# A two-layer graph kernel: transfers moved to SyncE, a GpSimd chunk held behind a sieve, the start and the end rearranged

## What was changed

Three transfers of the first step that ScalarE issued (store of the attended tile, load of the next `s_tile`, store of the query) are issued by SyncE. In the first step GpSimd's chunk 1 of the low part waits until VectorE has made the first half of the next tile's sieve; VectorE masks the second half of the row first and waits for the transposed low part only before the other half. The subtraction from the row's maximum is a tensor_scalar instead of a tensor_tensor. At the start the first adjacency tile waits for the fourth group of `x` and the second for the sixth, and TensorE and VectorE wait for the weights later. Transfers of the 127-row last tile are split into 112 and 15 rows. At the end GpSimd only centres and scales by gamma; VectorE adds beta to the first layer's output, takes the inverse deviations at once and finishes 25 tiles with one instruction each.

```diff
-PIECES = ((0, 6), (6, 12), (13, 19), (19, 25), (12, 13))
+PIECES = ((0, 7), (7, 13), (13, 19), (19, 25))
+SPREAD = TAIL - TAIL % 16
...
-            sp.dma_start(xcur[0:TAIL, NT - 1, :], x[(NT - 1) * P:N, :]).then_inc(x_in[NTEAM - 1], DMA)
+            for r0, r1 in ((0, SPREAD), (SPREAD, TAIL)):
+                sp.dma_start(xcur[r0:r1, NT - 1, :], x[(NT - 1) * P + r0:(NT - 1) * P + r1, :]).then_inc(x_in[NTEAM - 1], DMA)
...
+            def store_attended(t):
+                sp.wait_ge(xa_ready[0], t + 3)
+                sp.dma_start(xa_dram[tile_of(t // 2, t % 2)], ht[t % 2][:, :]).then_inc(xa_stored[0][t % 2], DMA)
+            def store_query(t):
+                b = t % 2
+                sp.wait_ge(qk_out, t + 2)
+                sp.dma_start(q_dram[1, tile_of(t // 2, b)], q_stage[DA * (1 - b):DA * (2 - b), :]).then_inc(q_stored[1], DMA)
+            def load_s(t):
+                sp.wait_ge(s_done[0], t + 1)
+                sp.dma_start(flat(s_tile[t % 2][:, :, :]), s_dram[tile_of(t // 2, t % 2)]).then_inc(s_in[0][t % 2], DMA)
...
                 sp.dma_start_transpose(turned_hi[:, :, :], natural_hi[:, :]).then_inc(hi_turned, DMA)
+                if t > 0:
+                    store_attended(t - 1)
+                if t + 2 < NT:
+                    load_s(t + 2)
...
-                sp.wait_ge(lo_made, t + 1)
+                sp.wait_ge(lo_made, t + 2)
                 sp.dma_start_transpose(turned_lo[:, :, :], natural_lo[:, :]).then_inc(lo_turned, DMA)
                 if t + 1 < NT:
                     move_flags(t + 1)
                 if t > 0:
+                    store_query(t - 1)
                     store_y(t - 1)
...
-            sp.dma_start(out[(NT - 1) * P:N, :], y_all[0:TAIL, NT - 1, :]).then_inc(out_done, DMA)
-            sp.wait_ge(out_done, DMA * (len(PIECES) + 1))
+            for r0, r1 in ((0, SPREAD), (SPREAD, TAIL)):
+                sp.dma_start(out[(NT - 1) * P + r0:(NT - 1) * P + r1, :], y_all[r0:r1, NT - 1, :]).then_inc(out_done, DMA)
+            sp.wait_ge(out_done, DMA * (len(PIECES) + 2))
...
-            pool.wait_ge(x_in[NTEAM - 2], DMA)
             for t in range(2):
+                pool.wait_ge(x_in[(NTEAM // 2, NTEAM - 2)[t]], DMA)
                 load_adj(t, 0, t)
...
                     if c % 2 == 0:
                         pool.wait_ge(hi_made, t * 2 + c // 2 + 1)
+                    if c == 1 and not is_last(t):
+                        pool.wait_ge(sieves, t + 2)
                     last = G.tensor_tensor(natural_lo[:, cols], window[:, cols], natural_hi[:, cols], ALU.subtract)
...
-            def normalise_result(t, m, b):
-                y, column = tile3(y_all, tile_of(m, b)), bass.ds(tile_of(m, b), 1)
+            def centre_result(t, m, b):
                 pool.wait_ge(y_moments, t + 1)
-                G.tensor_tensor(y, y, mean[:, column].broadcast_to([P, D]), ALU.add)
-                G.tensor_tensor(rstd[:, column], var[:, column], share, ALU.mult)
+                y = tile3(y_all, tile_of(m, b))
+                G.tensor_tensor(y, y, mean[:, bass.ds(tile_of(m, b), 1)].broadcast_to([P, D]), ALU.add)
                 pool.drain()
-                G.tensor_tensor(rstd[:, column], rstd[:, column], least_var, ALU.add)
-                pool.drain()
-                G.tensor_tensor(rstd[:, column], rstd[:, column], minus_half, ALU.pow)
-                pool.drain()
-                G.tensor_tensor(y, y, rstd[:, column].broadcast_to([P, D]), ALU.mult)
-                pool.drain()
-                G.tensor_tensor(y, y, gamma_sb, ALU.mult)
-                pool.drain()
-                G.tensor_tensor(y, y, beta_sb, ALU.add).then_inc(y_centred, 1)
+                G.tensor_tensor(y, y, gamma_sb, ALU.mult).then_inc(y_centred, 1)
...
-                        store_attended(*before)
...
-                    if more:
-                        act.wait_ge(s_done[0], t + 3)
-                        act.dma_start(flat(s_tile[b][:, :, :]), dram_tile(s_dram, tile_of(m + 1, b))).then_inc(s_in[0][b], DMA)
...
-                        store_query(*before)
...
-                        A.activation(y_sum[:, :], least_var, ACT.Sqrt)
+                        act.wait_ge(var_ready, 1)
+                        A.activation(rstd[:, 0:NT - 1], rstd[:, 0:NT - 1], ACT.Sqrt).then_inc(std_ready, 1)
...
             pe.wait_ge(consts_ready, 1)
-            pe.wait_ge(weights_in, DMA * 5)
...
             def multiply_weights():
+                pe.wait_ge(weights_in, DMA * 5)
...
             dve.wait_ge(consts_ready, 1)
-            dve.wait_ge(weights_in, DMA * 5)
...
             add_columns(at(0, 0))
+            dve.wait_ge(weights_in, DMA * 5)
...
-                    V.tensor_tensor(below_max(b), offsets[:, :], top.broadcast_to([P, 2]), ALU.subtract).then_inc(
-                        logits_copied[0], 1)
+                    V.tensor_scalar(below_max(b), offsets[:, :], top, None, ALU.subtract).then_inc(logits_copied[0], 1)
...
+                            last = V.scalar_tensor_tensor(out=sieve[:, 0:c1 - c0], in0=exps(b, c0, c1), scalar=cut, in1=exps(b, c0, c1),
+                                                          op0=ALU.is_lt, op1=ALU.mult, accum_out=sieved[:, h:h + 1])
+                            if told and h == 0:
+                                last.then_inc(sieves, 1)
...
-                        dve.wait_ge(lo_turned, t * DMA + DMA)
-                        take_above(b, False, 0, N // 2)
+                        dve.wait_ge(lo_made, t + 1)
+                        take_above(b, False, N // 2, N)
...
-                    take_above(b, s == 1, 0 if s == 1 else N // 2, N)
+                    if s == 0:
+                        dve.wait_ge(lo_turned, t * DMA + DMA)
+                    take_above(b, s == 1, 0, N if s == 1 else N // 2)
...
-            dve.wait_ge(y_centred, NT - 2)
+            dve.wait_ge(gamma_in, DMA * 2)
+            for home, n in x1_homes:
+                V.tensor_tensor(home, home, over_tiles(beta_sb, n), ALU.add)
+            dve.wait_ge(y_moments, NT - 1)
+            V.tensor_scalar(rstd[:, 0:NT - 1], var[:, 0:NT - 1], 1.0 / D, EPS, ALU.mult, ALU.add).then_inc(var_ready, 1)
+            dve.wait_ge(std_ready, 1)
+            V.reciprocal(rstd[:, 0:NT - 1], rstd[:, 0:NT - 1])
+            dve.drain()
+            dve.wait_ge(y_centred, NT - 1)
+            def finish(t):
+                return V.scalar_tensor_tensor(out=y_all[:, t, :], in0=y_all[:, t, :], scalar=rstd[:, t:t + 1], in1=x1_tiles[t],
+                                              op0=ALU.mult, op1=ALU.add)
             for t0, t1 in PIECES:
-                if t1 == HALF_T:
-                    V.tensor_tensor(x1_tiles[NT - 1], x1_tiles[NT - 1], beta_sb, ALU.add)
-                    dve.wait_ge(y_centred, NT - 1)
...
+                for t in range(t0, t1):
+                    last = finish(t)
                 last.then_inc(y_norm, 1)
```

More of the change, by code:

```diff
@@ L236, in graph_layers @@
         mass = prefix[:, 0:1]
-        row_powers = sb("row_powers", [P, 5])
-        share = row_powers[:, 4:5]
-        minus_half = row_powers[:, 3:4]
+        row_powers = sb("row_powers", [P, 3])
         least_var = row_powers[:, 2:3]
@@ L355, in graph_layers @@
         y_added = sem("y_added")
+        sieves = sem("sieves")
         last_turned = sem("last_turned")
@@ L387, in graph_layers @@
             (y_added, 1),
+            (lo_made, 1),
         ]
@@ L608, in _ @@
             G.memset(power[:, :], -1.0)
-            G.memset(minus_half, -0.5)
-            G.memset(share, 1.0 / D)
             G.memset(least_var, EPS)
@@ L775, in results @@
                 if not (isinstance(t, int) and t == 0):
-                    normalise_result(t - 1, m - 1 + b, 1 - b)
+                    centre_result(t - 1, m - 1 + b, 1 - b)
                 if not is_last(t):
@@ L1092, in _ @@
                     skewed_loop(act, step)
-            act.wait_ge(var_ready, 1)
+            act.wait_ge(var_ready, 2)
             A.activation(rstd[:, NT - 1:NT], rstd[:, NT - 1:NT], ACT.Sqrt).then_inc(std_ready, 1)
@@ L1400, in input_moments @@
             def input_moments(g):
-                dve.wait_ge(x_in[g], DMA * (2 if g == NTEAM - 1 else 1))
+                dve.wait_ge(x_in[g], DMA * (3 if g == NTEAM - 1 else 1))
                 moments_of(xcur, g).then_inc(moments_x, 1)
@@ L1662, in _, with rank @@
                 past, taken, junk = [lists[s][:, k * MOST:k * MOST + picks] for k in range(3)]
-                def rank(b):
+                def rank(b, told=False):
                     if s == 0:
                         for h, (c0, c1) in enumerate(((0, HALF), (HALF, N))):
-                            V.scalar_tensor_tensor(out=sieve[:, 0:c1 - c0], in0=exps(b, c0, c1), scalar=cut, in1=exps(b, c0, c1),
-                                                   op0=ALU.is_lt, op1=ALU.mult, accum_out=sieved[:, h:h + 1])
```

(26 more changed lines are left out.)

## The program it belongs to

```python
h = relu(layernorm(x))
x = x + A @ (h @ W + b) / colsum(A)[:, None]        # first layer
X = relu(layernorm(x))                              # second layer, two steps
S = adj + I;  Rf = S / rowsum(S);  Rb = S / colsum(S)[:, None]
Xf = Xb = Xa = X;  Z = 0
for s in range(2):
    logits = Xa @ W1 @ W2 @ (Xa @ W3).T
    A = softmax(logits where the largest probabilities first reach 0.9, else -inf)
    Xf = Rf @ Xf;  Xb = Rb @ Xb;  Xa = A @ Xa
    Z = Z + Xf @ U1[s] + Xb @ U2[s] + Xa @ U3[s]
out = x + layernorm(X + Z) * gamma + beta
```

## The kernel as it stood

| what | value |
|---|---|
| median of 3 runs | 1990.7 us (1989.97 to 1991.85) |
| profiled execution, own time | 1992.01 us |
| its span | 1990.0 us |
| PE busy | 1771.0 us, 89% |
| DVE busy | 1628.5 us, 82% |
| ACT busy | 1384.8 us, 70% |
| POOL busy | 712.7 us, 36% |
| mean granted TensorE clock | 0.96 |
| first step, 385 to 878 us: PE, DVE, ACT, POOL busy | 471.49, 447.87, 437.86, 210.34 us |
| second step, 1000 to 1900 us: PE, DVE, ACT, POOL busy | 837.40, 788.85, 651.02, 363.59 us |

### Its profile

How to read it: one execution, slowest core, us unless ns; L and a number is a source line. 1 busy time by engine, 2 the same in 40 slices (tenths; PEclk the granted TensorE clock), 3 DMA queues, 4 the chain that set the end, 5 groups by cost and what they waited for, 6 DMA issues and landing times.

```text
span 1990.0 us, 37779 instructions
## 1 busy us (share of the span) xinstructions
PE 1771.0 (89%) x11610; PEld 1303.4 (65%) x11610; DVE 1628.5 (82%) x3914; ACT 1384.8 (70%) x2278; POOL 712.7 (36%) x1260
## 2 busy tenths in 40 slices
PE   3999964899999999994876799999999999999997
PEld 3888832677777777773664466666657666666665
DVE  5444466899999999998874899999999999999995
ACT  5222266788888898884734768787878787777862
POOL 4000131244444444442332243434443445344451
PEclk9999986899999999997888899999999999999999
DMA  7899721444444444442434010101010101010104
GB/s 173 194 204 203 195 101 46 107 118 106 111 111 107 115 111 108 114 115 61 95 81 140 22 39 25 38 25 38 25 38 25 38 25 38 25 38 25 36 23 143
DMA packets 235395, 168.28 MB, mean 85 GB/s; under 512 B 188499, under 2 KB 220625, under 8 KB 235216
## 3 DMA queue, kind: packets, MB, share of 16 engines
q1 hardware_dynamic: 221312, 117.44, 21.7%
q0 software_dynamic: 3744, 22.14, 7.2%
q10 hardware_dynamic: 10288, 28.12, 4.2%
HBM read 107.99 MB, written 37.49 MB: 73 GB/s over the span
## 4 chain that ended last, share of the span: by engine, by line
issue 29%; DVE 23%; PE 17%; POOLq 12%; DVEq 8%; POOL 5%; ACT 3%; DMA 2%; ACTq 0%
DVE probs_t L1668 8%; DVE stats L1675 5%; POOLq L742 3%; PE lg L1224 2%; DMA probs_t<-row_scalars 2%; PE bank L1155 2%; PE bank L1154 2%; PE bank L1138 2%; POOL parts L750 2%; PE lg L1155 2%; PE lg L1154 2%; POOLq L740 2%; DVEq L1868 1%; DVE sorted_e L1694 1%; PE bank L1259 1%
## 5 line engine op out<-in xcount | busy, mean ns | idle before, releaser
L1247 PE MATMUL bank<-both,s_tile 128*128 128x512 f16 x1352 | 302.9, 381 | 16.6 <-issue 16.6
L1321 PE MATMUL bank<-xcur,probs_t 128*128 128x256 f32 x1352 | 296.1, 379 | 0.0
L1224 PE MATMUL lg<-k_t,q_tile 64*128 64x512 f32 (+1 forms) x820 | 193.7, 575 | 94.4 <-DVE expo L1562 87.5
L1321 PEld LDWEIGHTS bank<-xcur,probs_t 128*128 128x128 f32 x1352 | 254.9, 190 | 33.6
L670 POOL TENSOR_TENSOR window<-window,probs_t 128x832 f16<-128x832 f32 x104 | 215.1, 2069 | 81.2 <-ACT probs_t L974 68.7
L1562 DVE TENSOR_SCALAR_CACHE_REDUCE expo<-lg 128x1024 f32 (+1 forms) x208 | 206.9, 1023 | 45.0 <-PE lg L1224 28.3
L1247 PEld LDWEIGHTS bank<-both,s_tile 128*128 128x128 bf16 x1352 | 132.9, 98 | 166.9 <-issue 20.4
L1224 PEld LDWEIGHTS lg<-k_t,q_tile 64*128 64x128 f32 x820 | 70.1, 194 | 178.2 <-DVE expo L1562 120.6
L904 ACT ACTIVATE expo<-expo,below_max 128x3327 f32<-128x3327 f32 x52 | 159.6, 3069 | 24.6 <-DVE below_max L1573 21.8
L1049 ACT ACTIVATE probs_t<-bank 128x512 f32<-128x512 f32 (+1 forms) x182 | 95.0, 565 | 113.6 <-PE bank L1310 112.4
L1668 DVE SCALAR_TENSOR_TENSOR probs_t<-expo,mine 128x1664 f32 (+3 forms) x54 | 157.0, 2908 | 8.4 <-issue 8.0
(11 more groups left out here) (315 smaller groups left out, 3639.2 us busy)
## 6 DMA issues: line engine op xcount, KB each, us to landing
s_tile<-s_scratch SPq DMA_DIRECT2D x28, 832.0 KB, 4.5
expo<-in_adj POOLq DMA_DIRECT2D x25, 831.8 KB, 9.0
s_tile<-s_scratch ACTq DMA_DIRECT2D x24, 832.0 KB, 4.5
s_scratch<-s_tile SPq DMA_DIRECT2D x14, 832.0 KB, 9.2
s_scratch<-probs_t SPq DMA_DIRECT2D x6, 832.0 KB, 9.3
s_scratch<-window SPq DMA_DIRECT2D x6, 832.0 KB, 9.6
q_tile<-q_scratch SPq DMA_DIRECT2D x104, 32.0 KB, 2.1
xa_scratch<-ht ACTq DMA_DIRECT2D x26, 128.0 KB, 2.1
```

Source lines behind the costliest of these rows:

```text
L1224: last = T.matmul(lg[c % 2][:, h * CHUNK:h * CHUNK + w], q_tile[b][DA * h:DA * (h + 1), :], k_all[DA * h:DA * (h + 1), s, c0:c0 + w], star ...
L1247: last = T.matmul(s_ps[:, 0:width], s_tile[b][:, k, :], moving, start=(k == 0 and part == 0), stop=(k == NT - 1 and part == 1))
L1321: last = T.matmul(kept_ps[1][:, 0:D], probs_t[:, k * P:(k + 1) * P], xcur[:, k, :], start=(k == 0), stop=(k == NT - 1))
```

## On the chip

The edit saved 2.2% of the run time.

| | before | changed |
|---|---|---|
| median of 4 runs | 1990.6 us (1989.97 to 1991.85) | 1948.57 us (1946.9 to 1949.61) |
| ratio | | 0.9784, 95% interval 0.9771 to 0.9796 |
| span of the profiled execution | 1990.0 us | 1945.2 us |
| its own time | 1992.01 us | 1946.9 us |

What follows compares the result with a forecast made beforehand. The prediction took VectorE to set the first step's 26.0 us a tile, with TensorE a floor close under it. Savings of 22 (first step), 5 (start), 4 (end) and 3 us (second step) took 1990.7 to 1956.7 us, range 1942 to 1978.

Steps and rivals of the forecast that it cites:

- The sieves: First step, VectorE: first sieve falls to 1.95 us, second rises to about 3.4, together 6.10 down to about 5.35 us.
- the maximum's subtraction: First step, VectorE: the 549 ns subtraction from the row's maximum loses perhaps 0.3 us a tile.
- ScalarE loses three DMA issues, so it does not become the limit.: First step: ScalarE, busy 23.07 of 26.00 us a tile, is relieved of three issues and does not set the period.
- The low halves reach TensorE barely in time.: First step: low halves arrive just in time for TensorE, so 0.9 us a tile is counted instead of about 1.05.
- The path to a slower kernel that the forecast named: First step: low half lands 2 us late every tile, period 27 us, about 2003 us; chance of slower 0.04.
- Size of the first step: First step: 0.9 us saved a tile over 24 tiles, 22 us in all.
- The start: Kernel start: TensorE, waiting for the last weight until 27.37 us, begins about 5 us sooner, in a stage it bounds.
- The end: Kernel end: the last 127-row store, spread evenly, lands about 4 us sooner.
- The second step: Second step: GpSimd does less per tile and gets less in VectorE's way, perhaps 3 us in all, an estimate.

## Review

### Why the prediction was right, and where its steps were not

The forecast was 1957 us with a range of 1942 to 1978; measured were 1948.57. The main cause is the first step: 28.1 of the 44.8 us between the profiled executions. VectorE no longer waits inside its first sieve for GpSimd (3.41 to 1.95 us a tile), ScalarE no longer spends time on issuing transfers, and the load of the next adjacency tile is through before the transpose that TensorE waits for. There two parts of the change work only together. With GpSimd's chunk held behind the sieve alone, the kernel before took 2011.43 us; with the three transfers moved to SyncE alone, 1993.89; the changed kernel with the transfers given back to ScalarE took 1989.99 against 1948.57 with them on SyncE. With the chunk held and only the load moved, the first step was 7.9 us shorter than before; moving the two small stores as well gave the other 20.1.

- **The sieves.** Forecast: the first from 3.41 to 1.95 us, the second from 2.70 to 3.4, the maximum's subtraction 0.3 us less. Measured: 1.95, 3.06 and 0.32 less. A later instruction, the scan, took over 0.34 us of GpSimd's interference, which the forecast did not have. VectorE's four affected instructions went from 6.97 to 5.88 us a tile, forecast was 1.05 less. This mechanism was right.
- **The subtraction's cause was not its new form.** With the same tensor_scalar it took 576 ns with the two stores back on ScalarE, when ScalarE, and so GpSimd, ran late; in the kernel before with the chunk held, the old tensor_tensor took 160 ns, less than the 228 of the new form. What counts is whether a GpSimd chunk is under way.
- **"ScalarE loses three DMA issues, so it does not become the limit."** The prediction had VectorE alone set the period and gave this only a supporting part. But ScalarE already was as close to the limit: from 500 to 800 us no wait of ScalarE for VectorE's maximum shows in the kernel before, and with the three transfers moved alone it waits 16.8 us. With the two small stores back on ScalarE, whose issues took 0.35 and 0.50 us, the kernel took 1969.89 us, 21 us more. VectorE showed almost no idle time in either case, since it waited inside its instructions.
- **"The low halves reach TensorE barely in time."** True of the changed kernel, where they land 1.0 to 1.1 us before TensorE takes them up in most tiles, against some 3.1 us before. What was not seen is the 832 KB load of the next adjacency tile. Behind the held chunk the low part's transpose is later, and a load issued by ScalarE 2 to 3 us after it delays its landing from 4.8 to 7.6 us in the median. With only the load given back to ScalarE the changed kernel took 2010.04 us, 61 us more, and TensorE waited 67.7 us in 24 tiles for the transposed low half. The path to a slower kernel that the forecast named, a low half 2 us late in every tile, is what happened as soon as the load was not ahead of the transpose. SyncE issues it 4.8 us ahead of the transpose, and it lands after 4.6 us.
- **Size of the first step.** Forecast 22 us, measured 28.1. A typical tile fell from 25.95 to 24.95 us, by 1.0 and not by 0.9; the first tiles of the step, which took up to 27.8 us, gained 1.5 to 2.1 us each. Part of that may be the clock, whose granted share was 0.94 from 345 to 500 us before and 0.97 after.
- **The start, the term that failed.** Forecast 5 us, measured 0.8. TensorE did start 6.8 us earlier, but after 16 transposes it idled 7.07 us: the copies out of PSUM stand in VectorE's and ScalarE's streams behind the normalisation of `x`, which ended no earlier (first copies at 29.12 and 30.83 us before, 28.78 and 31.01 after). The forecast looked at what the first instruction waited for, and not at what the tenth would.
- **The end.** Forecast 4 us, measured 5.3: from the last store's issue to the end 7.7 us before and 2.4 after, and VectorE was ready 1.28 us before it would have mattered. The Trainium skill, "DMA: Bandwidth & Descriptors", section "Why a DMA increments its semaphore by 16 and not by 1", says that a transfer of 127 partitions goes to a single DMA engine; the trace agrees, with the 127 rows moving at about 24 GB/s before, and the same rows landing in 1.7 us as 112 and 15.
- **The second step, the other term that was mis-sized.** Forecast 3 us, measured 10.3. The kernel before with only GpSimd's scaling and addition of beta left out took 1981.43 us, its second step the same 831.5 us as the changed kernel's. The way was right, GpSimd getting less in VectorE's way, but the 3 us had no working behind them. VectorE's instructions in the second step became 10.6 us shorter in all: 5.1 us of it is one copy of 128x16 that had waited for GpSimd's addition of beta in 16 of 25 tiles (up to 0.56 us instead of 0.17). Another 1.5 us is a one-element instruction, held up where a GpSimd addition of 0.64 us had been carried through VectorE's 3.69 us instruction before it.

Three terms were too small by 6, 7 and 1 us and one too large by 4. The sum of 34 us stands against 42.0 between the medians; that it came this near is in part luck, as the start's miss cancels part of the others.

What stays open: how much of the 61 us with the load on ScalarE comes by the late flags, and how much by the clock (0.98 against 1.00); and whether the tensor_scalar form is worth anything by itself. Two kernels bear on that: both have the chunk held and the transfers on ScalarE, and in the first step they differ in that form alone. It took 705.2 us with the new form and 713.2 with the old, but the start differed too, and the ten runs of the one with the new form lie between 1986.3 and 2000.6 us.

### What to carry to other kernels

When an engine shows no idle time, compare its instructions with the same form elsewhere in the trace: the excess is a wait, and it can hide that another engine is just as close to the limit. Before a step is delayed by a few microseconds, look at which transfers start in the time into which it moves, and issue a large load so far ahead of a transfer that the next engine waits for that it has landed by then (4.8 us here; 2 us ahead was too little). An earlier first instruction is worth what the whole chain behind it can follow.

### What was not expected of the hardware

- One DMA load of 832 KB issued 2 to 3 us after a DMA transpose of 0.85 MB delayed the transpose's landing from 4.8 us to between 7.5 and 8.3 us in the median, on another issuing engine's queue. Issued by the transpose's own engine it left the median at 4.8 us when it was 4.8 us ahead, and raised it to 6.2 us when it was 1.6 to 2.4 us ahead. In these runs it was the overlap that counted, whichever engine issued the load.
- VectorE's short instructions wait for a GpSimd instruction as long ones do: in the mean of a kernel, a tensor_scalar of 128x2 took 228 ns in one and 576 ns in another, a scan of 128x32 from 313 to 1144 ns, and a copy of 128x16 took 0.17 us alone and up to 0.56 behind GpSimd. Those looked at singly end within 0.1 us of the end of GpSimd's instruction.
